# A gated linear-attention block with feed-forward: one state bank, a split state step and a four-bank ring

**Profile.** How to read it: one execution, slowest core, us unless ns; L and a number is a source line. 1 busy time by engine, 2 the same in 40 slices (tenths; PEclk the granted TensorE clock), 3 DMA queues, 4 the chain that set the end, 5 groups by cost and what they waited for, 6 DMA issues and landing times.

```text
span 951.8 us, 16643 instructions; the slowest of 8 cores (946.2 to 951.8 us)
## 1 busy us (share of the span) xinstructions
PE 870.5 (91%) x6235; PEld 421.9 (44%) x6336; DVE 342.4 (36%) x603; ACT 264.3 (28%) x483; POOL 123.2 (13%) x118
## 2 busy tenths in 40 slices
PE   0688669999999999989999999999999999999998
PEld 0345224454455445544444444444444444444443
DVE  3514663376557636546622221122222211111111
ACT  1362114833663472245641111111111110000000
POOL 3000010031111112233112111111110000000000
PEclk9999879999999999999999999999999999999999
DMA  9994412344553424996239666465524002223222
GB/s 226 165 168 72 111 33 46 92 110 101 110 106 120 90 56 104 155 157 120 68 90 141 80 78 78 59 74 61 62 23 45 1 1 87 91 91 112 107 89 89
DMA packets 117390, 87.31 MB, mean 92 GB/s; under 512 B 96064, under 2 KB 98368, under 8 KB 117312
## 3 DMA queue, kind: packets, MB, share of 16 engines
q0 software_dynamic: 59712, 29.60, 25.5%
q1 hardware_dynamic: 57600, 56.63, 23.2%
HBM read 85.40 MB, written 19.40 MB: 110 GB/s over the span
## 4 chain that ended last, share of the span: by engine, by line
PE 79%; DMA 6%; issue 5%; DVE 4%; ACT 4%; POOL 1%; ACTq 0%; DVEq 0%; SPq 0%; POOLq 0%
PE p_r L530 31%; PE p_r L542 17%; PE p_r L418 11%; PE p_r L405 6%; PE p_r L383 5%; PE p_r L514 4%; DMA s_wgu<-wui 3%; DMA s_wg<-wgT 2%; ACT s_e L768 1%; DVE s_wo L650 1%; PE p_b L455 1%; ACT s_q L813 1%; PE p_r L435 1%; PE p_s L470 1%; ACT s_k L817 1%
## 5 line engine op out<-in xcount | busy, mean ns | idle before, releaser
L530 PE MATMUL p_r<-s_x2T,s_wgu 128*128 128x512 bf16 x1497 | 330.6, 379 | 9.3 <-DMA s_wgu<-wui 5.8
L530 PEld LDWEIGHTS p_r<-s_x2T,s_wgu 128*128 128x128 bf16 x1536 | 149.4, 98 | 186.7 <-issue 7.8
L542 PE MATMUL p_r<-s_wd,s_hff 128*128 128x512 bf16 x752 | 165.1, 379 | 2.0 <-DVE s_hff L723 1.1
L723 DVE SCALAR_TENSOR_TENSOR s_hff<-p_r,s_act 128x512 bf16<-128x512 f32 x96 | 66.4, 692 | 249.9 <-PE p_r L530 239.6
L844 ACT ACTIVATE s_act<-p_r 128x512 f32<-128x512 f32 x96 | 57.2, 597 | 246.4 <-PE p_r L530 246.3
L542 PEld LDWEIGHTS p_r<-s_wd,s_hff 128*128 128x128 bf16 x768 | 75.1, 98 | 92.0 <-issue 1.6
L383 PE MATMUL p_r<-s_wg,s_xT 128*128 128x512 bf16 x279 | 69.3, 398 | 25.8 <-DMA s_wg<-wgT 14.0
L981 POOL TENSOR_TENSOR s_xr<-s_xr,s_bw 128x1024 f32<-128x1024 f32 x16 | 34.0, 2125 | 348.8 <-DMA s_xr<-xs 332.3
L731 DVE TENSOR_TENSOR s_x<-p_r,s_x 128x512 f32<-128x512 f32 x32 | 22.1, 692 | 144.9 <-PE p_r L542 144.9
L405 PE MATMUL p_r<-s_wv,s_xT 128*128 128x512 bf16 x280 | 65.5, 391 | 7.5 <-DVE s_wo L650 4.9
L418 PE MATMUL p_r<-s_xT,s_wk 128*128 128x512 bf16 (+1 forms) x312 | 63.0, 357 | 1.4 <-issue 1.1
(11 more groups left out here) (81 smaller groups left out, 688.7 us busy)
## 6 DMA issues: line engine op xcount, KB each, us to landing
s_xr<-xs SPq DMA_DIRECT2D x18, 512.0 KB, 6.5
x2d<-s_xr SPq DMA_DIRECT2D x16, 512.0 KB, 4.8
s_x<-x2d SPq DMA_DIRECT2D x16, 512.0 KB, 3.2
out<-s_x SPq DMA_DIRECT2D x16, 512.0 KB, 2.6
s_x<-xs SPq DMA_DIRECT2D x14, 512.0 KB, 5.5
s_wgu<-wgi POOLq DMA_DIRECT2D x24, 256.0 KB, 6.9
s_wgu<-wui POOLq DMA_DIRECT2D x24, 256.0 KB, 7.9
s_wd<-wdi POOLq DMA_DIRECT2D x8, 768.0 KB, 11.2
```

The lines of the kernel that those rows point to most:

```text
L530: mm = t.matmul(p_ring[b][:], s_wgu[hc % 4][:, at_w + TILE * j:at_w + TILE * (j + 1)], s_x2T[:, 2048 * j + 512 * t4:2048 * j + 512 * (t4 + ...
L542: mm = t.matmul(p_ring[b][:], s_hff[hc][:, TILE * ts:TILE * (ts + 1)], s_wd[:, D * hc + 512 * hf:D * hc + 512 * (hf + 1)], start=(hc == 0) ...
L723: v.scalar_tensor_tensor(s_hff[hc][:, 512 * t4:512 * (t4 + 1)], p_ring[bank[(*st, 0)]][:], SCL * SCL, s_act[i % 2][:], ALU.mult, ALU.mult) ...
```

**Old kernel.**

| what | value |
|---|---|
| median of three runs | 952.65 us |
| the profiled execution, its time and its span on the slowest core | 953.36 us, 951.8 us |
| PE, DVE, ACT busy | 870.5, 342.4, 264.3 us |
| PE busy from 215 to 512 us (attention and early feed-forward) | 278.47 of 297.00 us |
| PE busy from 110 to 160 us (wo step) | 41.08 of 50.00 us |
| chain that ended last | PE 79%, DMA 6%, issue 5%, DVE 4%, ACT 4% |
| PE waits for DVE s_wo (L650), at lines L405 and L370 | 4.9 and 3.7 us |

**Task.**

```python
def step(h, inp):                      # 16 heads of 64, one step per token
    q_t, k_t, v_t, a_t = inp
    h = a_t[..., None] * h + k_t[..., None] * v_t[..., None, :]
    return h, jnp.einsum('bhd,bhde->bhe', q_t, h)
# q, k, v are projections of layernorm(x); a = sigmoid of a fourth projection (Wg)
x = x + layernorm(y) @ Wo.T            # x: (1, 16384, 1024) float32
n = layernorm(x)
x = x + (silu(n @ wg.T) * (n @ wu.T)) @ wd.T   # hidden size 3072, integer weights scaled by 1/127
```

**Patch.** The two banks p_s become one, and the ring p_ring gets a fourth. Step A keeps the scores of both chunks and the state update of the first chunk; the update of the second chunk is a step of its own, A2, one tile of the ring further on. TensorE's A2 waits until VectorE has added the first chunk's update (v_add). VectorE's add and multiply of the second chunk move to A2 as well. In windows 16 and 17 the queue gives one tile, so A2 is directly ahead of B there.

```diff
@@ -105,8 +105,8 @@
     out += [("KT", 0, 0), ("KT", 0, 1), ("KT", 1, 0), ("KT", 1, 1)]
     out += [u for u in p0 if u[0] == "V"]
     rest = [u for u in p1 if u[0] == "K"] + [("KT", w, hf) for w in (2, 3) for hf in range(2)] + [u for u in p1 if u[0] in "QV"]
-    out += [("A", 0)] + take(rest, 3) + [("ln1", 6), ("n1", 6)] + take(rest, 1) + [("A", 1)]
-    out += take(rest, 4) + [("ln1", 7), ("n1", 7)] + take(rest, 2) + [("wo",), ("xr", 2), ("xr", 3)]
+    out += [("A", 0)] + take(rest, 2) + [("A2", 0)] + take(rest, 1) + [("ln1", 6), ("n1", 6)] + take(rest, 1)
+    out += [("A", 1)] + take(rest, 2) + [("A2", 1)] + take(rest, 2) + [("ln1", 7), ("n1", 7)] + take(rest, 2) + [("wo",), ("xr", 2), ("xr", 3)]
     out += take(rest, 4) + [("ln1", 8), ("n1", 8)] + take(rest, 4) + [("ln1", 9), ("n1", 9)] + rest + [("vs", 2)]
 
     early, late, last = hidden_order()
@@ -129,7 +129,9 @@
             w = TB[g] + i
             n = counts[i]
             out.append(("A", w))
-            out += take(queue, n[0])
+            out += take(queue, 1)
+            out.append(("A2", w))
+            out += take(queue, n[0] - 1)
             out.append(("B", w))
             out += take(queue, n[1])
             if w + 8 < NW:
@@ -250,9 +252,9 @@
     s_x2 = [at(f"s_x2{i}", D, F32, 192 + 4 * i) for i in range(2)]
     s_act = [at(f"s_act{i}", 512, F32, 203 + 2 * i) for i in range(2)]
 
-    p_ring = [nc.alloc_psum_tensor(f"p_r{i}", [TILE, 512], F32) for i in range(3)]
+    p_ring = [nc.alloc_psum_tensor(f"p_r{i}", [TILE, 512], F32) for i in range(4)]
     p_b = [nc.alloc_psum_tensor(f"p_b{i}", [TILE, 512], F32) for i in range(2)]
-    p_s = [nc.alloc_psum_tensor(f"p_s{i}", [TILE, 512], F32) for i in range(2)]
+    p_s = nc.alloc_psum_tensor("p_s", [TILE, 512], F32)
     p_m = nc.alloc_psum_tensor("p_m", [TILE, 512], F32)
 
     S = nc.alloc_semaphore
@@ -293,7 +295,7 @@
     n_ring = 0
     for st in steps:
         for i in range(RING.get(st[0], 0)):
-            bank[(*st, i)] = n_ring % 3
+            bank[(*st, i)] = n_ring % 4
             n_ring += 1
 
     f_at = {}
@@ -337,7 +339,7 @@
             e.wait_ge(x2t_in[i], 16 * 2)
 
     def tensor_program(t):
-        busy = [None, None, None]
+        busy = [None] * 4
 
         def ring(key):
 
@@ -345,6 +347,18 @@
             if busy[b] is not None:
                 t.wait_ge(*busy[b])
             return b
+
+        def states(w, par):
+
+            if w or par:
+                t.wait_ge(v_add, 2 * w + par)
+            rows = slice(C * par, C * (par + 1))
+            for h in range(16):
+                hp, p = h % 2, h // 2
+                mm = t.matmul(p_s[64 * hp:64 * (hp + 1), C * p:C * (p + 1)],
+                              s_km[w % 2][rows, 64 * h:64 * (h + 1)],
+                              s_V[w % V_RING][rows, 64 * h:64 * (h + 1)], start=True, stop=True)
+            mm.then_inc(pe_st, 1)
 
         for st in steps:
             kind = st[0]
@@ -461,16 +475,9 @@
                 else:
                     t.wait_ge(kt_in[w % 2], 16 * (w // 2 - NKT // 2 + 1))
                 t.wait_ge(a_v, 2 * (w + 1))
-                for par in range(2):
-                    if w:
-                        t.wait_ge(v_add, 2 * (w - 1) + par + 1)
-                    rows = slice(C * par, C * (par + 1))
-                    for h in range(16):
-                        hp, p = h % 2, h // 2
-                        mm = t.matmul(p_s[par][64 * hp:64 * (hp + 1), C * p:C * (p + 1)],
-                                      s_km[w % 2][rows, 64 * h:64 * (h + 1)],
-                                      s_V[w % V_RING][rows, 64 * h:64 * (h + 1)], start=True, stop=True)
-                    mm.then_inc(pe_st, 1)
+                states(w, 0)
+            elif kind == "A2":
+                states(st[1], 1)
             elif kind == "B":
                 w = st[1]
                 g, wl, r = group_of(w), place(w), w - 2
@@ -559,6 +566,22 @@
             v.wait_ge(*own.last)
             v.tensor_scalar(st[:, 15:16], st[:, 12:13], -1.0, None, ALU.mult).then_inc(sem, 1)
             own.saw(sem)
+
+        def carry(w, par):
+
+            ci = 2 * w + par
+            v.wait_ge(pe_st, ci + 1)
+            v.wait_ge(*((v_h, ci) if ci else own.last))
+            v.tensor_tensor(s_ht[:], p_s[:], s_h[ci % 3][:], ALU.add).then_inc(v_add, 1)
+            own.saw(v_add)
+            v.wait_ge(*own.last)
+            e0 = 8 * (2 * place(w) + par)
+            v.tensor_tensor(
+                s_h[(ci + 1) % 3][:].rearrange("p (q o) -> p q o", o=C),
+                s_ht[:].rearrange("p (q o) -> p q o", o=C),
+                s_ec[group_of(w) % 2][:, e0:e0 + 8].unsqueeze(2).broadcast_to([TILE, 8, C]),
+                ALU.mult).then_inc(v_h, 1)
+            own.saw(v_h)
 
         v.memset(s_h[0][:], 0.0).then_inc(v_m, 1)
         own.saw(v_m)
@@ -659,20 +682,9 @@
                         v.tensor_tensor(s_P[w % 2][:, 512 * par:512 * (par + 1)], p_b[par][:],
                                         s_mask[:], ALU.mult).then_inc(v_mask, 1)
                         own.saw(v_mask)
-                for par in range(2):
-                    ci = 2 * w + par
-                    v.wait_ge(pe_st, ci + 1)
-                    v.wait_ge(*((v_h, ci) if ci else own.last))
-                    v.tensor_tensor(s_ht[:], p_s[par][:], s_h[ci % 3][:], ALU.add).then_inc(v_add, 1)
-                    own.saw(v_add)
-                    v.wait_ge(*own.last)
-                    e0 = 8 * (2 * wl + par)
-                    v.tensor_tensor(
-                        s_h[(ci + 1) % 3][:].rearrange("p (q o) -> p q o", o=C),
-                        s_ht[:].rearrange("p (q o) -> p q o", o=C),
-                        s_ec[g % 2][:, e0:e0 + 8].unsqueeze(2).broadcast_to([TILE, 8, C]),
-                        ALU.mult).then_inc(v_h, 1)
-                    own.saw(v_h)
+                carry(w, 0)
+            elif kind == "A2":
+                carry(st[1], 1)
             elif kind == "B":
                 w = st[1]
                 r = w - 2
```

**Outcome.** New time over old: 0.9934, so faster.

The changed kernel takes 947.7 us against 953.2 us for the kernel before on the same chip, a ratio of 0.9934 with a 95% interval of 0.991 to 0.9958: faster by 5.5 us on the medians. It was forecast at 952.0 us, as likeliest within 0.3%. In some executions of any of these kernels the cores of one die run at a lower clock than the others; those executions are left out of all comparisons, and of the base kernel of the experiments two executions remain.

A forecast was written before the change was run, and what follows sets the result against it. TensorE was taken to bound the kernel, busy 278.47 of 297.00 us from 215 to 512 us. About 7 us won by the fourth bank against 6 us lost to second passages gave 952.0 us, between 945 and 958 us.

The forecast's parts named there:

- a gain by the ring: TensorE's waits for a tile to be read out: a fourth bank gives them back, about 7 us in all.
- a cost by a second passage: In 14 steady windows with a tile between A and A2: 0.43 us lost for a pair, 6 us in all.
- the wait for the first add: At A2: mostly met, as the add ends at 310.70 and a filler begun 0.3 us earlier ends near 310.9.
- the likeliest case: Whole kernel: time within 0.3% of the kernel before, 6 us lost and 7 us won; chance 0.40.
- 2 us were forecast: Ahead of the wo step: 2 us won from the gate tiles' 6.2 us of waits for ScalarE's s_k.
- 2 us forecast: Value tile's 4.9 us wait for s_wo, beside 3.7 us at another line: 2 us won by running ahead.
- 3 us were forecast: Steady stage: 1.3 us of waits for ScalarE's s_e and a handful of smaller ones, 3 us counted.
- The way to the other side: VectorE late: A2 stalls half a us in each window, early waits come back, 959 us; slower by over 0.3%: 0.26.

The follow-up runs named there:

- the base kernel of the experiments: The kernel before with its 42 transposing DMA transfers replaced by plain copies of the same bytes, ring of three, no split: 953.8 and 951.4 us.

**Why the prediction was off in size.**

**The main cause.** The fourth bank of the ring made the kernel faster. The runs that show it have plain copies in place of the transposing transfers. With copies the change gains as much as without (946.3 us against 951.4 and 953.8 us), and the windows in which a core walks over its tokens keep their lengths within 0.13 us up to window 13. With the second chunk's update behind its filler tile in both kernels, going from three banks to four takes the time from 957.2 to 946.3 us, 10.9 us; without that split (the bank comes from moving the sums elsewhere, in both), from a ratio of 1.0021 to one of 0.9896 to the kernel before on the same chip, 11.9 us. The split by itself, with a ring of three, makes the kernel slower: 957.2 us against 951.4 and 953.8 us for the same kernel without it. The change gains 5.5 us because the first is larger than the second.

**What was right.** The prediction set a gain by the ring against a cost by a second passage from wide (128x512) to small (64x64) matmuls, and expected the wait for the first add to be covered by the filler tile. All three hold: the wait for the add is 0.4 us in the whole run, the cost is there (0.3 us in a window of 20.2 us), and the gain is there. The time, 947.7 us, lies in its range of 945 to 958 us. Not right was the likeliest case: 7 us won against 6 us lost, so no visible change.

**The gain was sized too low: 11 us, not 7.** It was taken from the list of TensorE's waits. Between the two kernels with the split, ring of three and ring of four, the starts of the steps place it so (differences of the medians of eight cores): ahead of the wo step (the products with Wo, once, before the first own window 2) 3.4 us (108.6 to 105.2 us; 2 us were forecast), from the wo step to window 2 2.3 us (48.4 to 46.1 us; 2 us forecast), in windows 2 to 13 4.3 us (257.9 to 253.6 us), and in window 17 and its feed-forward tiles 1.0 us (25.65 to 24.64 us); for the last two together 3 us were forecast. That makes 11.0 us.

Ahead of the wo step the forecast let TensorE run ahead by one tile, once, out of 6.2 us of waits at seven stops. Three of these stops, 4.3 us, are in the first pass over the gate tiles; little is won there, since the next input tile comes no earlier. The other four are in the second pass, 1.9 us on the list, and an L tile stops there for another 0.7 us. From this pass come 2.4 of the 3.4 us, and from the transposes of keys right behind it 0.6 us; but not as one tile of running ahead. ScalarE works on each gate tile and the L tile made from it (running sums of the gates' logarithms) in four passes, one set every 2.23 to 2.29 us in both kernels as long as gate tiles follow one another. With three banks TensorE goes at this pace too (gate tiles start at 56.69, 58.93, 61.22 us); with four it runs ahead, one gate tile every 1.95 us (54.81, 56.76, 58.71 us). In the kernel before:

```profile
56.69 1.89 PE L383 MATMUL p_r<-s_wg,s_xT 128*128 128x512 bf16 x8 [0.47 <-ACT s_k L817]
...
58.93 1.89 PE L383 MATMUL p_r<-s_wg,s_xT 128*128 128x512 bf16 x8
...
61.22 1.89 PE L383 MATMUL p_r<-s_wg,s_xT 128*128 128x512 bf16 x8 [0.18 <-ACT s_k L817]
```

and in the changed kernel:

```profile
54.81 1.89 PE L397 MATMUL p_r<-s_wg,s_xT 128*128 128x512 bf16 x8
...
56.76 1.89 PE L397 MATMUL p_r<-s_wg,s_xT 128*128 128x512 bf16 x8
...
58.71 1.89 PE L397 MATMUL p_r<-s_wg,s_xT 128*128 128x512 bf16 x8
```

That is 0.3 us won for each gate tile. Behind them each round has two key tiles as well. There ScalarE has time to spare (its four passes last from 67.79 to 70.14 us, in a round of 4.5 us), and still TensorE stops in every round with three banks, because the last of the four passes ends after the bank is wanted. With four banks the round takes 3.8 us. One such stop in the kernel before, timeline:

```profile
69.55 0.59 ACT L817 ACTIVATE s_k<-p_r 128x512 bf16<-128x512 f32 x1
...
70.28 1.89 PE L383 MATMUL p_r<-s_wg,s_xT 128*128 128x512 bf16 x8 [0.67 <-ACT s_k L817]
```

and the changed kernel at the same place of the order:

```profile
66.81 0.59 ACT L829 ACTIVATE s_k<-p_r 128x512 bf16<-128x512 f32 x1
66.83 1.89 PE L397 MATMUL p_r<-s_wg,s_xT 128*128 128x512 bf16 x8
```

Before, the gate tile starts when ScalarE has read out the L tile in its bank; after the change it starts while ScalarE still reads, because it has another bank.

From the wo step to window 2 a part of the 2.3 us is clock. Two waits of 3.7 and 4.9 us became two of 3.4 us, and the granted share of TensorE's clock from 110 to 160 us rose from 0.88 (before) to 0.97 (after), the number behind the busy times of the five engines (first before, then after):

```profile
110.00:160.00 50.00, 41.08 (x234) 18.56 (x238) 24.08 (x40) 8.73 (x16) 8.38 (x6) 0.88 0.28 65
...
110.00:160.00 50.00, 42.53 (x309) 20.11 (x313) 27.91 (x47) 12.97 (x23) 8.38 (x6) 0.97 0.22 59
```

Among the cores of the kernel before, those at the lower clock for some 11 us of this stage take 47.2 to 47.6 us for it, those with 13 us 48.2 to 48.4 us. How large the part of the clock is was not measured: in the kernel with four banks and no split some cores are at the lower clock for 16 us and take 46.7 us.

In windows 2 to 13 the listed waits shrink by 2.5 us (from 160 to 400 us) and the windows by 4.3 us: the list shows less than a stop costs. Seven stops are gone, four of gate tiles behind s_e and three of L tiles behind s_V, 3.5 us on the list. From the start of one tile's weight loads to the start of the next tile's, these seven steps are shorter by 0.64 us (four times) and 0.74 to 0.83 us (three times), 5.0 us in sum, some 0.2 us more for each than its listed idle time. About 0.8 us come back as later waits in windows 2 and 6.

**The cost was sized too high: about 4 us, not 6.** The forecast took 0.43 us for a passage pair, in 14 windows. That was read from one timeline with modelled ends of matmuls. Six windows with key, query and value tiles alone as filler measure 0.3 us each (20.2 to 20.5 us). Windows 3, 7 and 11 show none with a ring of three: the L tile that stops there comes later behind the split-off update and stops for less, and the split takes 0.9 us off the waits. In windows 2 to 13 the split costs 257.9 - 255.3 = 2.6 us; windows 14 and 15 show no cost clear of the differences between cores. It costs another 1.4 us ahead of window 2, which the forecast left out: 0.5 us of it (108.1 to 108.6 us) ahead of the wo step, where the two warm-up windows have a second passage too, the other 0.9 us unexplained. The Trainium skill, page TensorEngine Tiling (Array Packing), section Key Properties, says that a change of tiling mode drains TensorE; the 0.3 us per window agree with that, though no run here separates a drain from other causes.

**The way to the other side did not happen.** The second update was feared to stall for half a us in each window. Without the filler tile it would have been far worse: with no filler between the two updates the add is waited for 1.65 us at each of 18 steps, TensorE's clock falls to its lower level at 12 of these waits on the slowest core, and the kernel takes 989.1 us. So the filler tile is what makes one state bank affordable: a price of about 4 us buys a bank worth 11 us.

**What was given back.** Step A of window 14 starts 7.1 us earlier than before the change, step A of window 16 5.3 us (446.8 to 441.5 us), the down-projection 6.4 us. Window 14, where the feed-forward tiles begin, takes 17.0 us before and 21.7 us after at the median, with copies 16.2 and 17.8 us, and differs by up to 6 us from core to core in both kernels (15.7 to 20.8 us before, 16.5 to 22.1 us after). TensorE waits there on some cores for weight transfers (s_wgu) and on others for nothing that the profile shows (3.1 us in step B of the slowest core after the change). What of it belongs to the change is open.

**What to carry to other kernels.**

When TensorE stops for a buffer to be read out, count the rounds in which the stop comes back, and not only its listed length. Where the reading engine's work fits into the round but ends after the bank is wanted, one more bank removes the stop from every round, and the time falls by more than the list of waits adds up to. Where another wait ends at the same time (here the next input tile), the listed wait is not gained. Banks that serve a short dependency (here one state bank per chunk) are worth merging if independent work already in the queue fits into the gap; left unfilled, the gap cost twice here, in waiting and in clock. The cost of an extra change between wide and small matmuls is best read from whole periods of two kernels (20.2 against 20.5 us) and not from gaps between modelled ends.

**What the runs showed of the hardware.**

In the kernel without a filler tile between the two updates, a wait of TensorE of 1.64 us, with small matmuls on either side of it, was followed by wide matmuls at the lower clock: 15 in 4.92 us where 15 take 3.40 us at the upper one, with a granted share of 0.50 from 326 to 329 us. The same waits in windows 3, 4, 7 and 11 made the window only 1.4 to 1.7 us longer, so the fall did not follow every one. The Trainium skill, page TensorE: Matmul & The Clock Gate, section HAM oscillation, describes matmuls in bursts with waits between that start each burst at the lower clock. This case agrees with it in part: the granted share is 0.94 against 1.00 from 300 to 400 us, but the waits are shorter than those described there, and not every burst behind one began at the lower clock.

Idle time between the modelled ends of matmuls came out too small: seven stops that the list puts at 3.5 us had made the steps 5.0 us longer, from the start of one tile's weight loads to the start of the next tile's.
